# Attention probabilities transposed by one DMA for each query tile, and P·V in matmuls of 128 columns

### What does this kernel compute?

```python
scores = jnp.einsum('bqhd,bkhd->bhqk', q, k) * scale
scores = jnp.where(causal[None, None], scores, -jnp.inf)
probs = jax.nn.softmax(scores.astype(jnp.float32), axis=-1).astype(q.dtype)
out = jnp.einsum('bhqk,bkhd->bqhd', probs, v)
```

### What was edited?

`emit_softmax` issues one transpose of each tile, of 4·t blocks of 128x128, into a region of `Pt` of that tile, without waiting for it to land. Three semaphores, one for each `P2` buffer, count the landings for the exponentials and for `P·V`. Since `Pt` is now ordered by tile, `P·V` takes one matmul of 128 columns for each pair of key block and tile, 144 a head, each with its own weight load.

```diff
-        PTOFF = []
-        _o = 0
-        for kc in range(32):
-            PTOFF.append(_o)
-            _o += (8 - kc // 4) * 128
-        NPT = _o
...
+        PTS = [0] * 10
+        for t in range(1, 10):
+            PTS[t] = PTS[t - 1] + 4 * (t - 1) * 128
+        NPT = PTS[9]
+
+        def tpp_val(gslot):
+            return 16 * (gslot // 3 + 1)
...
-            s_tp = sem("s_tpC")
+            s_tpp = [sem(f"s_tp{i}") for i in range(3)]
...
-                        sca.wait_ge(s_tp.h, tp_count_after(gs - 3))
+                        sca.wait_ge(s_tpp[gs % 3].h, tpp_val(gs - 3))
...
                 for t in range(8, 0, -1):
+                    gs = 8 * h + (8 - t)
                     syn.wait_ge(s_sscl.h, scl_at[t])
-                    for qd in range(t):
-                        if h >= 1:
-                            syn.wait_ge(s_pvq.h,
-                                        PVQ0 + 8 * (h - 1) + qd + 1)
-                        dst = Pt[:, PTOFF4[qd]:
-                                 PTOFF4[qd] + 4 * (8 - qd) * 128].rearrange(
-                            "k (b q) -> k b q", b=4)[
-                            :, :, (t - 1 - qd) * 128:(t - qd) * 128]
-                        src = P2[u2_of[t]][:, qd * 512:(qd + 1) * 512] \
-                            .rearrange("q (b k) -> q b k", b=4)
-                        s_tp.inc(syn.dma_start(dst, src, transpose=True), 16)
-                    syn.wait_ge(s_tp.h, s_tp.n)
-                    tp_q[t - 1] = s_tp.n
...
+                    if h >= 1:
+                        syn.wait_ge(s_pvq.h, PVQ0 + 8 * (h - 1) + t)
+                    nb = 4 * t
+                    dst = Pt[:, PTS[t]:PTS[t] + nb * 128].rearrange(
+                        "k (b q) -> k b q", b=nb)
+                    src_ = P2[u2_of[t]][:, 0:nb * 128].rearrange(
+                        "q (b k) -> q b k", b=nb)
+                    s_tpp[gs % 3].inc(
+                        syn.dma_start(dst, src_, transpose=True), 16)
...
-                ten.wait_ge(s_tp.h, tp_q[0])
+                gl = 8 * h + 7
+                for p in range(3):
+                    ten.wait_ge(s_tpp[p].h, tpp_val(gl - ((gl - p) % 3)))
                 for kc in range(32):
                     tmin = kc // 4 + 1
-                    qlo = (tmin - 1) * 128
-                    reg = PTOFF[kc]
-                    lhsT = V2[vb][:, kc * 256 + hh * 128:
-                                  kc * 256 + hh * 128 + 128]
-                    if qlo < 512:
-                        nA = (5 - tmin) * 128
-                        ten.matmul(pO[:, qlo:512], lhsT, Pt[:, reg:reg + nA],
-                                   start=(kc == 0), stop=(kc == 15))
-                        i = ten.matmul(pO[:, 512:1024], lhsT,
-                                       Pt[:, reg + nA: reg + nA + 512],
-                                       start=(kc == 0), stop=(kc == 31))
-                    else:
-                        i = ten.matmul(pO[:, qlo:1024], lhsT,
-                                       Pt[:, reg: reg + (9 - tmin) * 128],
-                                       start=False, stop=(kc == 31))
+                    for t in range(tmin, 9):
+                        i = ten.matmul(
+                            pO[:, (t - 1) * 128: t * 128],
+                            V2[vb][:, kc * 256 + hh * 128:
+                                   kc * 256 + hh * 128 + 128],
+                            Pt[:, PTS[t] + kc * 128: PTS[t] + kc * 128 + 128],
+                            start=(kc == 0 and t in (1, 5)),
+                            stop=(kc == 15 and t == 4) or (kc == 31 and t == 8))
```

More of the change, by code:

```diff
@@ L853, in emit_softmax, with emit_pv @@
             def emit_softmax(h, scl_at, u2_of):
-                tp_q = {}
                 for t in range(8, 0, -1):
+                    gs = 8 * h + (8 - t)
                     syn.wait_ge(s_sscl.h, scl_at[t])
-                    for qd in range(t):
-                        if h >= 1:
-                            syn.wait_ge(s_pvq.h,
-                                        PVQ0 + 8 * (h - 1) + qd + 1)
-                        dst = Pt[:, PTOFF4[qd]:
-                                 PTOFF4[qd] + 4 * (8 - qd) * 128].rearrange(
-                            "k (b q) -> k b q", b=4)[
-                            :, :, (t - 1 - qd) * 128:(t - qd) * 128]
-                        src = P2[u2_of[t]][:, qd * 512:(qd + 1) * 512] \
-                            .rearrange("q (b k) -> q b k", b=4)
-                        s_tp.inc(syn.dma_start(dst, src, transpose=True), 16)
-                    syn.wait_ge(s_tp.h, s_tp.n)
-                    tp_q[t - 1] = s_tp.n
-                return tp_q
-            def emit_pv(h, tp_q):
+                    if h >= 1:
[7 more added lines that the diff above has]
+                        syn.dma_start(dst, src_, transpose=True), 16)
+            def emit_pv(h):
                 hh = h % 2
@@ L912, in build_nc @@
             emit_vbuild(0)
-            tpq = {}
             for h in range(NH):
@@ L920, in build_nc @@
                 if h >= 1:
-                    emit_pv(h - 1, tpq[h - 1])
+                    emit_pv(h - 1)
                 emit_s(h, [6, 5, 4, 3, 2, 1], stt)
-                tpq[h] = emit_softmax(h, stt[2], stt[3])
+                emit_softmax(h, stt[2], stt[3])
                 if h % 2 == 1 and g + 1 <= 7:
@@ L928, in build_nc @@
                     load_q(h + 2)
-            emit_pv(NH - 1, tpq[NH - 1])
+            emit_pv(NH - 1)
             barrier()
```

### What did one profiled run look like?

The page is one execution under the profiler, slowest core; times in us unless marked ns, Lnnn a source line. Parts: engine busy times, 40 slices in busy tenths (PEclk is TensorE's granted clock), DMA queues, the critical chain, the costliest instruction groups (busy, mean ns, idle before and its releaser), DMA issues.

```text
span 4712.7 us, 39688 instructions; the slowest of 8 cores (4649.1 to 4712.7 us)
## 1 busy us (share of the span) xinstructions
PE 3371.5 (72%) x13690; PEld 1347.7 (29%) x13690; DVE 1548.5 (33%) x2223; ACT 884.8 (19%) x1040; POOL 305.7 (6%) x352
## 2 busy tenths in 40 slices
PE   3678655646656566555665394699999999999993
PEld 1233211212212123121221130244444444444430
DVE  1115524434343343443434115221221221221244
ACT  1111111113343333433334001000000000000011
POOL 0010000000000000000000000011111111111100
PEclk9989978876656567676666696899999999999996
DMA  7052253202232322323222651559558657758601
GB/s 107 0 76 26 25 68 55 38 17 49 51 68 52 68 51 51 68 57 63 46 46 60 158 49 16 66 50 102 72 58 86 77 66 73 77 62 76 81 9 71
DMA packets 750836, 281.64 MB, mean 60 GB/s; under 512 B 701233, under 2 KB 730417, under 8 KB 750514
## 3 DMA queue, kind: packets, MB, share of 16 engines
q0 software_dynamic: 422736, 179.59, 32.4%
q1 hardware_dynamic: 327906, 99.51, 9.6%
HBM read 348.99 MB, written 18.87 MB: 78 GB/s over the span
## 4 chain that ended last, share of the span: by engine, by line
PE 61%; SPq 11%; DMA 10%; DVE 10%; issue 4%; ACT 3%; another core or an unknown queue 1%; DVEq 0%; ACTq 0%; POOL 0%; POOLq 0%
PE pdnE L1294 11%; SPq L867 11%; PE puE L1259 10%; PE pgE L1251 9%; DMA Pt<-P 5%; PE ppeA L404 4%; DMA wuE<-su 3%; PE paC L806 3%; PE paC L810 3%; PE pdD L1057 2%; PE paC L744 2%; PE paC L717 2%; PE pkvB L527 2%; PE pqcA L312 2%; DVE smx L837 2%
## 5 line engine op out<-in xcount | busy, mean ns | idle before, releaser
L806 PE MATMUL paC<-K,qnC 128*128 128x512 bf16 x576 | 299.6, 520 | 412.1 <-ACT S L823 257.6
L1251 PE MATMUL pgE<-x1b,wgE 128*128 128x512 bf16 x2304 | 524.5, 381 | 14.4 <-DMA wgE<-sg 12.9
L1259 PE MATMUL puE<-x1b,wuE 128*128 128x512 bf16 x2304 | 526.3, 382 | 11.1 <-DMA wuE<-su 11.1
L1294 PE MATMUL pdnE<-O_sb,wdE 128*128 128x512 bf16 x2304 | 505.5, 383 | 24.0 <-issue 24.0
L770 ACT ACTIVATE P<-S,smn 128x4096 bf16<-128x4096 f32 (+7 forms) x128 | 283.2, 2213 | 540.5 <-DMA Pt<-P 538.0
L1270 DVE CAST usE<-puE 128x512 bf16<-128x512 f32 x144 | 99.6, 691 | 850.6 <-ACT gsE L1266 490.8
L1266 ACT ACTIVATE gsE<-pgE 128x512 bf16<-128x512 f32 x144 | 86.0, 597 | 1400.2 <-PE puE L1259 1195.8
L837 DVE TENSOR_REDUCE smx<-S 128x1 f32<-128x4096 f32 (+7 forms) x128 | 326.8, 2553 | 22.8 <-ACT S L823 8.2
L1294 PEld LDWEIGHTS pdnE<-O_sb,wdE 128*128 128x128 bf16 x2304 | 226.4, 99 | 303.0 <-issue 37.1
L1251 PEld LDWEIGHTS pgE<-x1b,wgE 128*128 128x128 bf16 x2304 | 225.8, 98 | 290.9 <-issue 23.0
L1259 PEld LDWEIGHTS puE<-x1b,wuE 128*128 128x128 bf16 x2304 | 226.4, 98 | 288.4 <-issue 21.3
(11 more groups left out here) (190 smaller groups left out, 2869.8 us busy)
## 6 DMA issues: line engine op xcount, KB each, us to landing
wgE<-sg POOLq DMA_DIRECT2D x64, 512.0 KB, 8.2
wuE<-su POOLq DMA_DIRECT2D x64, 512.0 KB, 10.1
wdE<-sd POOLq DMA_DIRECT2D x64, 512.0 KB, 15.6
xkB<-xf POOLq DMA_DIRECT2D x8, 2048.0 KB, 17.9
Pt<-P SPq DMA_TRANSPOSE x576, 2.4
xsum<-xo SPq DMA_DIRECT2D x1, 8192.0 KB, 39.3
woD<-wo POOLq DMA_DIRECT2D x16, 512.0 KB, 7.3
out<-xsum SPq DMA_DIRECT2D x1, 8192.0 KB, 22.0
```

Source lines behind the costliest of these rows:

```text
L806: ten.matmul(pa[w][:, bk * 512:bk * 512 + 512], qn_sl[u][:, qc0:qc0 + 128], K2[:, hh * S + o: hh * S + o + 512], start=True, stop=False)
L1251: i = ten.matmul(pg[w][:], wg_sl[sl][:, dc * 128:(dc + 1) * 128], x1b[:, dc * TOK + tt * 512: dc * TOK + tt * 512 + 512], start=(dc == 0), ...
L1259: i = ten.matmul(pu[w][:], wu_sl[sl][:, dc * 128:(dc + 1) * 128], x1b[:, dc * TOK + tt * 512: dc * TOK + tt * 512 + 512], start=(dc == 0), ...
L1294: i = ten.matmul(pdn[w][:], wd_sl[dsl][:, oc * 128:(oc + 1) * 128], h_buf[:, ic2 * TOK + tt * 512: ic2 * TOK + tt * 512 + 512], start=(ic2 ...
```

### How fast was the old version?

| | us |
|---|---|
| median of 3 runs | 4718.15 (4717.34 to 4731.4) |
| profiled execution, its own time | 4713.83 |
| span of its slowest core (core 6) | 4712.7 |
| spans of the eight cores | 4649.1 to 4712.7 |

### What did the forecast say?

It took SyncE's transposes and the softmax to bound each attention head; 10 us gained less 2 us for P·V, over 16 heads, is 128 us, so 4590 us, range 4400 to 4725 (faster 0.79, same 0.05, slower 0.16).

### Faster or slower?

Change in run time: -7.8%.

| | before | after |
|---|---|---|
| median, us | 4726.87 (10 runs) | 4355.86 (10 runs) |
| ratio, 95% interval | | 0.9223 (0.9206 to 0.9239) |
| ScalarE idle ahead of the exponentials until a transpose landed, us | 538.0 | 167.4 |

The changed kernel is 7.8% faster. In some runs one half of the cores, or both, are granted a lower clock than otherwise and the time is longer, so every ratio here is of the runs without that (medians 4717.75 and 4350.91 us, 367 us apart), and the rows of the changed kernel come from core 3 (4342.2 us), the slowest of the half that kept the higher clock in the profiled run. The rows of before are from core 6.

A forecast was written before the change was run, and what follows sets the result against it.

The forecast's parts named there:

- What bounds the stage: Attention stage: transposes of rows 8 to 4 hold 48.5 us of a head's 84.8; scores, P·V and softmax the other 36.3.
- The waits: SyncE's queue in attention: the wait after each row costs about 1.3 us beyond the pitch of the issues.
- The size of a transpose: Rows 8 to 4: issue time proportional to size, 1.22 us a block, so 38 us instead of 48.5, 10 us a head.
- the charge of 2 us a head: P·V: 144 small matmuls instead of 48 wider ones cost 2 us a head for dispatch and lower clock at the start.
- The forecast's way to a slower time: Large transposes gain nothing, small P·V pairs take 0.11 us each, 15.8 instead of 10.3 us a head: 4806 us; slower 0.16.
- The other case: Transpose issue at nearly a fixed price: softmax alone holds rows 8 to 4, perhaps 25 us, time towards 4370 us; no chance given.

### Why was the prediction right in its direction and wrong in its size?

The main cause of the measured gain (4355.86 us against 4726.87, ratio 0.9223) is that SyncE issues fewer and larger transposes. Before, a head needed 36 of 128x512, each 1.31 us behind the last, while the DMA engines need only 0.61 us for the data of one. With eight transposes of whole rows the queue no longer sets the pace (its issues had 11% of the chain of work that ended last, and have 1% now), and ScalarE's wait for transposes ahead of the exponentials falls from 538.0 to 167.4 us, as much as the 367 us gained. Cutting the whole rows back into pieces, with all else as changed, loses most of it (0.9765). A smaller part, 2.4 or 2.5%, is the wait after each row that the change drops.

- **What bounds the stage: right.** A row is what one query tile has to transpose, row t being t pieces of 128x512. The forecast split a head's 84.8 us into 48.5 us in which the transposes of rows 8 to 4 hold the softmax, and 36.3 us of the next head's scores, P·V and softmax. In the head read after the change these are 23.3 and 36.9 us. Only the first part moved; over all 16 heads it fell from 48.1 to 25.1 us.
- **The waits: right.** A wait after each row was priced at 1.3 us, which is 6.5 us for the five rows. With the waits alone taken away, the kernel took 0.9751 of the time before, about 7 us a head; put back into the changed kernel they cost 2.4% (0.9466 against 0.9223).
- **The size of a transpose: the step that failed.** The forecast said: "I take its time as proportional, at the 1.22 us of a block." So rows 8 to 4 were given 38 us. Measured one at a time, a transpose of eight times the data takes 5.1 us on SyncE's queue and lands 6.7 us after its issue, where one piece takes 1.17 and 2.4; proportional would be 9.8 us on the queue. Each further 128x512 adds 0.61 us to the landing, and two pieces' worth take hardly longer on the queue than one (1.22 and 1.17 us). The 1.22 us was for the greater part a price for each transpose, not for its data. The issue times of the trace before could not tell the two apart, as all 576 transposes had one size; but while pieces were issued without a pause the 16 DMA engines were busy for only 0.49 of the time, a sign that the data needed less. Over 16 heads this term is (38 - 25.1) x 16 = 206 us of the 235 from 4590 to 4355; nearly all of the rest is the charge for P·V below.
- **P·V: the charge of 2 us a head was wrong.** It put 32 us into the sum that were not found: with the layout and the narrow P·V alone the kernel took 1.0014 (0.9976 to 1.0053) of the time before. 144 matmuls of 128 columns, each with a weight load, take 10.66 us against 10.25, both at a clock of 0.50 in the first half of the time, and 8.20 us against 7.97 at full clock; the mean over all heads is the same (9.85 against 9.88). The forecast's way to a slower time, 0.11 us for each small matmul, is near what they take at a clock of 0.50 (49 in 5.08 us), but only the first half of the time ran at it.
- **The range.** The other case, an issue at a nearly fixed price with rows 8 to 4 in perhaps 25 us and the time near 4370 us, was named and came closest (25.1 us, 4355.86), but the range ended above it, at 4400. Its number is partly luck: the issue has no nearly fixed price (1.17 to 5.1 us), and rows 8 to 4 are not held by the softmax alone, as it had it. The DMA engines are now busy throughout that stretch, and ScalarE still waits 167.4 us for landings. With no row that shows a second size, the range should have held both cases.

The Trainium skill, "DMA: Bandwidth & Descriptors", Rules for kernel authors, advises to coalesce many small transfers into one large one, and says that under 64 KB one pays mostly overhead. The runs agree with the direction; but the pieces here were 128 KB (128x512 values of two bytes), and still an issue every 1.31 us fed engines that needed 0.61.

### What carries over to other kernels?

Where a queue issues many transfers of one size back to back, the times of the issues can't say whether an issue's price belongs to the transfer or to its data; before a forecast leans on proportion, look for a second size and at the busy share of the DMA engines (here 0.49 while the issues had no pause), and if neither settles it keep both cases in the range. Compare the pitch of the issues with what the DMA engines need for the data: here 1.31 against 0.61 us, and the queue was the larger limit, the waits between rows the smaller. Narrow matmuls need not cost anything: here 144 with a weight load each took as long as 48 wider ones, to within 0.4 us; price them from a run of such matmuls in the trace.

### What did the runs show of the hardware?

- The time of a DMA transpose on SyncE's queue is flat for small ones and then grows with size: 1.17, 1.22, 1.44, 2.00, 3.20, 4.34 and 5.12 us for 1, 2, 3, 4, 5, 7 and 8 times 128x512 with nothing else in flight.
- Matmuls of 128 columns with a weight load each ran at 57 ns apiece at full clock (144 in 8.20 us). The Trainium skill, "TensorE: Matmul & The Clock Gate", Back-to-back issue gap, gives about 81 ns as the sustained spacing of such pairs; the trace has less.
- A transpose of six times 128x512 that shared the DMA engines with a load of 384 KB landed 8.0 us after its issue (7.2 to 10.8 in the 14 heads with such a load); in the two heads without a load it took 5.53.
- While rows 8 to 4 were transposed, the 16 DMA engines had a busy share of 0.45 (89 GB/s) with pieces and 1.02 (193 GB/s) with whole rows.
